# Keys and values first in a linear-attention layer, and zero products on TensorE during the first loads

## The edit

In layer 1, k and v are mixed and projected first, then w's hidden part; the projections of w, r and g, the sum over k r u and its product with v, come between the first spreads and scans, and the silu of g after the scans. The five mixes lie in the order k, v, w, r, g (the rows of maa_w1 and maa_w2 are arranged to match), and the PSUM banks follow. The gathered outputs go to bank 1 and not 3. In attention, the values are projected ahead of the queries. At the start, 44 products of a zeroed tile with itself run on TensorE in turns between the first real ones; the load of the fold weights for q and k is cut in two and that of the first x goes out over two queues. In layer 0's first half ScalarE copies out every second transposed tile in place of three in four, VectorE the rest. `TURNS` has new lists for all four engines (for TensorE, stream 0 is the fold, 1 scores, 2 transposes, 3 values, 4 and 5 the groups, 6 the means, 7 the zero products); only the first lines are shown.

```diff
+IDLE = 44
...
-TURNED_BY_ACT = [i % 4 != 3 for i in range(len(HEADS))]
+TURNED_BY_ACT = [i % 2 == 0 if i < G_HEADS else i % 4 != 3 for i in range(len(HEADS))]
...
     tensor=(
-        (0, 1), (6, 2), (0, 2), (1, 2), (6, 1), (1, 1), (0, 1), (1, 1), (6, 1), (2, 2), (1, 1), (2, 2), (1, 3), (2, 2), (1, 2), (3, 2), (2, 2),
...
+        (7, 17), (6, 1), (7, 8), (6, 1), (7, 4), (0, 1), (7, 3), (0, 1), (7, 2), (1, 1), (7, 4), (0, 1), (7, 1), (6, 1), (7, 5), (6, 1), (1, 1),
+        (0, 1), (1, 1), (4, 1), (1, 1), (2, 1), (1, 1), (2, 3), (1, 3), (2, 2), (1, 2), (4, 1), (2, 2), (1, 1), (3, 2), (2, 2), (4, 1), (2, 2),
...
         early = [m[:, 0].rearrange("p a b c -> p a (b c)") for m in av]
-        tT, tg, hd = ([m[:, i] for m in early] for i in range(3))
+        tT, tg = ([m[:, i] for m in early] for i in range(2))
+
+        hd = [m[:, 0, 0] for m in mix]
...
-            def samples(g, dst, src, signal, swapped=False):
-                for r, o in pairs_of(g, src, swapped):
+            def samples(g, dst, src, signal, swapped=False, halves=slice(0, 2)):
+                for r, o in pairs_of(g, src, swapped)[halves]:
                     sp.dma_start(dst[r, g * PAIRS:(g + 1) * PAIRS, :], o).then_inc(signal, 16)
 
             def weights(dst, lo, hi, signal):
                 sp.dma_start(dst, wts_d[:, lo:hi]).then_inc(signal, 16)
 
-            samples(0, x_n, x, ld_x[0])
+            samples(0, x_n, x, ld_x[0], halves=slice(0, 1))
             weights(wts[:, 0:N_WTS0 - N_FOLD], N_FOLD, N_WTS0, ld_id)
+            weights(fold_w[:, N_QK // 2:N_QK], N_QK // 2, N_QK, ld_qk)
             samples(0, c_n, ctx, ld_ctx[0])
...
             def l0_fold():
-                pe.wait_ge(ld_qk, 16)
+                pe.wait_ge(ld_qk, 32)
...
+            def idle_products():
+
+                pe.wait_ge(idle_p, 1)
+                for _ in range(IDLE):
+                    mm(bank[5][:, 0:P], kvrg[0][:, 0, 0, 0:P], kvrg[0][:, 0, 1, 0:P], start=True, stop=True).then_inc(idle_mm, 1)
+                    yield
...
+                    if u == 1:
+                        pe.wait_ge(idle_mm, IDLE)
...
+                channel_major(g, R[g][1], "Wk", mix[g][:, 0], "rkv_p")
+                yield
+                pe.wait_ge(*at(g, "mix_x", 2))
+                pe.wait_ge(*at(g, "mix_tmp", 3))
+                channel_major(g, R[g][2], "Wv", mix[g][:, 1], "rkv_p")
+                yield
+                pe.wait_ge(*at(g, "mix_x", 3))
+                pe.wait_ge(*at(g, "mix_tmp", 4))
                 for t in range(CT):
-                    last = mm(R[g][2][0:DD, 0:TOK], w("dec_w1", t), mix[g][:, 0, t, :], start=t == 0, stop=t == 1)
+                    last = mm(R[g][3][0:DD, 0:TOK], w("dec_w1", t), mix[g][:, 2, t, :], start=t == 0, stop=t == 1)
                 last.then_inc(on(g, "dech_p"), 1)
                 yield
-                pe.wait_ge(*at(g, "mix_x", 2))
-                pe.wait_ge(*at(g, "mix_tmp", 4))
-                channel_major(g, R[g][0], "Wk", mix[g][:, 1], "rkv_p")
-                yield
-                pe.wait_ge(*at(g, "dech", 1))
-                for o in range(CT):
-                    last = mm(R[g][3][:, o * TOK:(o + 1) * TOK], w("dec_w2")[0:DD, o * P:(o + 1) * P], hd[g][0:DD, :], start=True, stop=True)
-                last.then_inc(on(g, "decw_p"), 1)
-                yield
-                pe.wait_ge(*at(g, "mix_x", 3))
-                pe.wait_ge(*at(g, "mix_tmp", 5))
-                channel_major(g, R[g][1], "Wv", mix[g][:, 2], "rkv_p")
-                yield
-                pe.wait_ge(*at(g, "mix_x", 4))
-                channel_major(g, R[g][2], "Wr", mix[g][:, 3], "rkv_p")
-                yield
-                pe.wait_ge(*at(g, "mix_x", 5))
-                pe.wait_ge(*at(g, "decw", 1))
-                channel_major(g, R[g][3], "Wg", mix[g][:, 4], "rkv_p")
-                yield
-                pe.wait_ge(*at(g, "ruk", 1))
-                for o in range(CT):
-                    last = mm(R[g][0][:, o * TOK:(o + 1) * TOK], w("sum8"), yc[g][:, o, :], start=True, stop=True)
-                last.then_inc(on(g, "ruk_p"), 1)
-                yield
-
                 def spread(k):
-                    pe.wait_ge(*(at(g, "wkv_a", k - 1) if k >= 2 else at(g, "rkv", 3)))
+                    pe.wait_ge(*(at(g, "wkv_a", k - 1) if k >= 2 else at(g, "rkv", 2)))
...
                     spread(k)
                     yield
-                    if k == 1:
+                    if k == 0:
+                        pe.wait_ge(*at(g, "dech", 1))
+                        for o in range(CT):
+                            last = mm(R[g][3][:, o * TOK:(o + 1) * TOK], w("dec_w2")[0:DD, o * P:(o + 1) * P], hd[g][0:DD, :], start=True, stop=True)
+                        last.then_inc(on(g, "decw_p"), 1)
+                        yield
+                    elif k == 1:
+                        pe.wait_ge(*at(g, "mix_x", 4))
+                        pe.wait_ge(*at(g, "mix_tmp", 5))
+                        channel_major(g, R[g][0], "Wr", mix[g][:, 3], "rkv_p")
+                        yield
+                    elif k == 2:
+                        pe.wait_ge(*at(g, "mix_x", 5))
+                        pe.wait_ge(*at(g, "decw", 1))
+                        channel_major(g, R[g][3], "Wg", mix[g][:, 4], "rkv_p")
+                        yield
+                    elif k == 3:
+                        pe.wait_ge(*at(g, "ruk", 1))
+                        for o in range(CT):
+                            last = mm(R[g][0][:, o * TOK:(o + 1) * TOK], w("sum8"), yc[g][:, o, :], start=True, stop=True)
+                        last.then_inc(on(g, "ruk_p"), 1)
+                        yield
+                    elif k == 4:
                         pe.wait_ge(ld_w[2], 16)
                         pe.wait_ge(*at(g, "bonus", 1))
                         channel_major(g, R[g][0], "ca_k", ctxT[g], "ctx_p")
                         yield
-                    elif k == 3:
+                    elif k == 6:
                         pe.wait_ge(*at(g, "ctx_k", 1))
                         values_by_parity(g, R[g][0], "ca_v", ctxT[g], "ctx_p")
                         yield
-                    elif k == 5:
-                        pe.wait_ge(fold_a, 4)
-                        pe.wait_ge(*at(g, "ctx_x", 1))
-                        channel_major(g, R[g][0], "x_k", ctxT[g], "ctx_p")
...
+                act.wait_ge(*at(g, "rkv_p", 1))
+                copy(flat(kT[g]), R[g][1], on(g, "rkv"))
+                yield
+                act.wait_ge(*at(g, "rkv_p", 2))
+                copy(flat(vT[g]), R[g][2], on(g, "rkv"))
+                yield
                 act.wait_ge(*at(g, "dech_p", 1))
-                A(hd[g][0:DD, :], R[g][2][0:DD, 0:TOK], ACT.Tanh).then_inc(on(g, "dech"), 1)
-                yield
-                act.wait_ge(*at(g, "rkv_p", 1))
-                copy(flat(kT[g]), R[g][0], on(g, "rkv"))
+                A(hd[g][0:DD, :], R[g][3][0:DD, 0:TOK], ACT.Tanh).then_inc(on(g, "dech"), 1)
...
-            act.dma_start(fold_w[:, 0:N_QK], wts_d[:, 0:N_QK]).then_inc(ld_qk, 16)
+            act.dma_start(x_n[D0:P, 0:PAIRS, :], x[0:G].rearrange("(p b) l c -> b l p c", b=2)[1]).then_inc(ld_x[0], 16)
+            act.dma_start(fold_w[:, 0:N_QK // 2], wts_d[:, 0:N_QK // 2]).then_inc(ld_qk, 16)
...
+            pool.memset(kvrg[0][:, 0], 0.0).then_inc(idle_p, 1)
...
+                for f, name in enumerate(("maa_k", "maa_v", "maa_w", "maa_r", "maa_g")):
                     dve.wait_ge(*at(g, "mix_p", f + 1))
                     for t in range(CT):
-                        last = V.scalar_tensor_tensor(mix[g][:, f, t, :], R[g][(f + 1) % 4][:, t * TOK:(t + 1) * TOK], col(name, t), sx[g][:, t, :], ALU.add, ALU.mult)
+                        last = V.scalar_tensor_tensor(mix[g][:, f, t, :], R[g][f % 4][:, t * TOK:(t + 1) * TOK], col(name, t), sx[g][:, t, :], ALU.add, ALU.mult)
                     last.then_inc(on(g, "mix_tmp"), 1)
...
+                def ruk():
+                    dve.wait_ge(*at(g, "rkv", 3))
+                    for t in range(CT):
+                        last = V.scalar_tensor_tensor(yc[g][:, t, :], rT[g][:, t, :], col("faaaa", t), kT[g][:, t, :], ALU.mult, ALU.mult)
+                    last.then_inc(on(g, "ruk"), 1)
+
+                def bonus():
+                    dve.wait_ge(*at(g, "ruk_p", 1))
+                    V.tensor_tensor(flat(ybon[g]), R[g][0], flat(vT[g]), ALU.mult).then_inc(on(g, "bonus"), 1)
+
+                def silu():
+                    dve.wait_ge(*at(g, "eg", 1))
+
+                    V.scalar_tensor_tensor(flat(sg[g]), flat(sg[g]), 1.0, R[g][3], ALU.add, ALU.mult).then_inc(on(g, "silu"), 1)
 
                 def outer(k):
+                    if k == 0:
+                        dve.wait_ge(*at(g, "rkv", 2))
...
                     if k + 2 < 8:
                         outer(k + 2)
                         yield
+                    if k < 2:
+                        (ruk, bonus)[k]()
```

(76 more changed lines are left out.)

## The program it belongs to

```python
x = layer0(x, ctx)        # cross attention, 8 heads, over q = Wq xn and k, v = Wkv ctx
# layer 1
xa = ln(x); sx = shifted(xa) - xa
t = tanh((xa + sx * maa_x) @ maa_w1).reshape(B, L, 5, -1)
mw, mk, mv, mr, mg = einsum('blfd,fdc->fblc', t, maa_w2)
xw, xk, xv, xr, xg = (xa + sx * (maa_i + m_i) for i in "wkvrg")
w = exp(-exp(time_decay + tanh(xw @ decay_w1) @ decay_w2))
r, k, v = xr @ Wr.T, xk @ Wk.T, xv @ Wv.T
g = silu(xg @ Wg.T)
for l in range(L):                       # per head, state s of 8 x 8
    a = k[l][:, None] * v[l][None, :]
    out[l] = r[l] @ (faaaa * a + s)
    s = a + w[l][:, None] * s
y = group_norm(out); x = x + (y * g) @ Wo.T
x = x + sigmoid(xr2 @ fWr.T) * (square(relu(xk2 @ fWk.T)) @ fWv.T)
x = layer3(layer2(x))     # self and cross attention, MLP; small cross attention
```

## The kernel as it stood

| | before |
|---|---|
| time, median of 3 runs | 350.46 us (350.35 to 350.94) |
| profiled execution's own time | 351.08 us |
| its span (slowest core) | 349.3 us |
| PE busy | 304.7 us (87%) |
| DVE busy | 218.4 us (63%) |
| ACT busy | 179.6 us (51%) |
| POOL busy | 123.0 us (35%) |
| PE busy in 0 to 8 us | 2.00 us |
| PE busy in 40 to 80 us | 39.84 us |
| PE busy in 200 to 220 us | 20.00 us |

### Its profile

How to read it: one execution, slowest core, us unless ns; L and a number is a source line. 1 busy time by engine, 2 the same in 40 slices (tenths; PEclk the granted TensorE clock), 3 DMA queues, 4 the chain that set the end, 5 groups by cost and what they waited for, 6 DMA issues and landing times.

```text
span 349.3 us, 6455 instructions; the slowest of 8 cores (344.3 to 349.3 us)
## 1 busy us (share of the span) xinstructions
PE 304.7 (87%) x2430; PEld 223.1 (64%) x2430; DVE 218.4 (63%) x489; ACT 179.6 (51%) x488; POOL 123.0 (35%) x128
## 2 busy tenths in 40 slices
PE   2698999999799999999986999976798679797893
PEld 2575676676447777755554678835576557586781
DVE  1456655643756368989765559998758975484103
ACT  2059788877567566636932344426134444363342
POOL 6035644554353734242430430051027711450200
PEclk9999999999999999999998999996999989999998
DMA  8998920000000000000000000000000000000001
GB/s 174 280 286 221 339 65 3 1 2 0 2 0 2 2 2 0 2 0 3 0 3 0 0 2 0 2 2 0 3 0 2 3 0 2 2 0 2 0 0 63
DMA packets 6511, 12.82 MB, mean 37 GB/s; under 512 B 3408, under 2 KB 5584, under 8 KB 5968
## 3 DMA queue, kind: packets, MB, share of 16 engines
q1 hardware_dynamic: 6192, 11.96, 12.2%
q10 hardware_dynamic: 288, 0.44, 0.5%
HBM read 11.87 MB, written 0.52 MB: 35 GB/s over the span
## 4 chain that ended last, share of the span: by engine, by line
PE 66%; DVE 16%; ACT 7%; issue 6%; DMA 2%; SPq 1%; POOL 1%; DVEq 0%; ACTq 0%; POOLq 0%
PE psum L476 10%; PE psum L499 9%; PE psum L517 8%; PE psum L534 6%; PE psum L540 5%; PE psum L788 4%; PE psum L795 3%; PE psum L642 3%; ACT p L883 3%; DVE av L1350 2%; PE psum L470 2%; PE psum L482 2%; DMA fold_w<-in_wts_dram 2%; PE psum L757 2%; PE psum L528 1%
## 5 line engine op out<-in xcount | busy, mean ns | idle before, releaser
L1086 POOL TENSOR_TENSOR p<-p,rs 128x512 f32<-128x512 f32 x64 | 66.5, 1059 | 89.3 <-DVE rs L1250 89.3
L883 ACT ACTIVATE p<-psum,nm 128x256 f32<-128x256 f32 x128 | 59.2, 478 | 21.2 <-DVE nm L1242 16.3
L1242 DVE TENSOR_REDUCE nm<-psum 128x2 f32<-128x512 f32 x64 | 41.7, 679 | 27.8 <-PE psum L476 27.5
L499 PE MATMUL psum<-wts,p 128*128 128x128 f32 x256 | 39.0, 285 | 2.1 <-ACT pt L840 2.1
L499 PEld LDWEIGHTS psum<-wts,p 128*128 128x128 f32 x256 | 28.7, 144 | 16.9 <-issue 12.5
L476 PE MATMUL psum<-c_n,q 64*128 64x256 f32 x128 | 38.1, 424 | 1.2 <-ACT q L865 0.9
L476 PE MATMUL psum<-c_w,q 64*128 64x256 f32 x128 | 37.9, 423 | 0.6 <-ACT p L883 0.5
L840 ACT ACTIVATE pt<-psum 128x512 f32<-128x512 f32 x48 | 28.1, 602 | 19.3 <-PE psum L499 19.2
L517 PE MATMUL psum<-pt,v 128*64 128x256 f32 x256 | 31.6, 386 | 0.0
L476 PEld LDWEIGHTS psum<-c_n,q 64*128 64x128 f32 x128 | 23.2, 199 | 6.3 <-ACT q L865 2.2
L883 ACT ACTIVATION_READ_ACCUMULATOR p<-psum,nm 128x1 f32 x128 | 26.8, 210 | 0.0
(11 more groups left out here) (202 smaller groups left out, 604.9 us busy)
## 6 DMA issues: line engine op xcount, KB each, us to landing
wts<-in_wts_dram SPq DMA_DIRECT2D x1, 3072.0 KB, 19.0
wts<-in_wts_dram SPq DMA_DIRECT2D x1, 2240.0 KB, 16.4
wts<-in_wts_dram SPq DMA_DIRECT2D x1, 1664.0 KB, 8.6
wts<-in_wts_dram SPq DMA_DIRECT2D x1, 1536.0 KB, 10.4
x_n<-in_x_dram SPq DMA_DIRECT2D x4, 128.0 KB, 5.2
c_n<-in_ctx_dram SPq DMA_DIRECT2D x4, 128.0 KB, 4.7
c_w<-in_ctx_dram SPq DMA_DIRECT2D x4, 128.0 KB, 4.9
out_dram<-xh SPq DMA_DIRECT2D x2, 256.0 KB, 2.2
```

What stands on the lines that cost most here:

```text
L499: last = tr(turn_bank(i)[:, kt * C + qt * P:kt * C + (qt + 1) * P], p0[:, i % 4, qt, kt * P:(kt + 1) * P], ident)
L883: last = A(p0[:, i % 4, qt, :], use_banks(u)[e][:, qt * C:(qt + 1) * C], ACT.Exp, bias=nm0[:, i % 8, qt:qt + 1], accum_out=rs0[:, i % 8, q ...
L1086: GT(p, p, rs0[:, i % 8].unsqueeze(2).to_broadcast([P, 2, C]), ALU.mult).then_inc(l0_div, 1)
L1242: V.tensor_reduce(nm0[:, i % 8, :], two(use_banks(u)[e]), AX, ALU.max, negate=True).then_inc(l0_max, 1)
```

## On the chip

Change in run time: +3.9%.

The changed kernel takes 364.4 us (363.66 to 365.1, 4 runs) against 350.7 us on the same chips: ratio 1.0394, 95% interval 1.0364 to 1.0424. It is slower, by 13.7 us. The prediction was 346.3 us.

What follows compares the result with a forecast made beforehand. Two stretches were taken to decide: the start, with TensorE at half rate, and the second group's layer 1, where VectorE waits for TensorE, then is the limit. 350.46 - 2.5 - 2.2 + 0.5 = 346.3 us, range 342.3 to 350.0.

Steps and rivals of the forecast that it cites:

- The early full rate: At the start, zero products bring TensorE to full rate some 8 us earlier: 4 us back, 1 to 2 us cost; term -2.5 us.
- An earlier scan is an earlier end: Second group's layer 1: 4.5 us of projections leave the path ahead of the scans, some 2.3 us enter VectorE's stretch; term -2.2 us.
- The first group's layer 1 costs nothing under a full TensorE: The first group's layer 1 runs under a full TensorE, so its change was counted as nothing.
- The new turns may lose 0.5 us: The new turns may lose some of the gain: term +0.5 us.
- The rival: Full rate no earlier, 44 products delay first scores by 2 us, scans start no earlier: 352.5 us; slower given 0.14.

## Review

### Why the prediction was wrong

The prediction said 346.3 us, 4 us faster; the change made the kernel slower by 13.7 us (364.4 against 350.7 us). The main cause is the new layer 1 with the order of turns made for it and for layer 0: both together, without zero products and with the old order behind them, took 357.9 against 350.3 us, 7.6 us of the loss. With the new order of attention and MLP as well, the kernel took 359.8 us, and with the zero products, which bring a lower clock on four cores, 364.4 us. On the mean of the eight cores, the changed kernel's first scores come 2.4 us later than before, the rest of layer 0 takes 1.0 us more, the second group's way from there to its last scan 2.5 us less, the way on to the addition of Wo's product 3.7 us more, and all behind it 7.2 us more, 4.1 us on the four cores that never show the level of 0.82.

*The early full rate.* Predicted: zero products bring TensorE to full rate some 8 us earlier, which gives back 4 us and costs 1 to 2 us, 2.5 us won in all. The mechanism was right: full rate came near 7 us instead of 26 us, and the first query took 1.06 instead of 2.03 us. Both terms were mis-sized. Ten products of 0.1 to 0.2 us were assumed between real work. Behind the first 17, which took 0.39 us each at half rate, there were 27 more at 0.26 us on the mean, 7.1 us in all, and the idle time of TensorE up to 20 us, which all 44 had to fill, fell only from 9.1 to 1.3 us. With the new start alone the first scores came 2.4 us later, layer 0 took 2.7 us less from there, and the kernel took 349.1 against 350.0 us: 1 us of gain instead of 2.5.

*An earlier scan is an earlier end.* Predicted: 4.5 us of projections leave the path ahead of the second group's scans, 2.3 us of VectorE work enter it, 2.2 us are left. Up to the last scan this came true: with the second group's layer 1 new and the first group's old, the way from the end of layer 0 to the last scan was 2.0 us shorter, in the changed kernel 2.5 us. The step that failed is the silent one, that what is won at the last scan is kept: from there to the addition of Wo's product both took 3.7 us more (18.6 against 14.9 us). One pair of cores, where it was 3.1 us, shows where: 2.0 us of it is VectorE's new order, which masks four tiles of the first group's scores (2.48 us) ahead of the addition of the second group's gathered outputs. An exponential ahead of a square root took 0.5 us more, silu and one more maximum and subtraction ahead of a reciprocal 0.9 us, and transposes ahead of the last group-norm product 0.6 us; 0.8 us came back behind it. Behind Wo the kernel with the second group's layer 1 alone lost 1.6 us more. TensorE ran at its lower level for longer there: on that pair the granted clock was 0.75 instead of 0.96 from 240 to 260 us, and a product of eight took 3.78 instead of 1.99 us. The half rate was in the profile before, at 187 us, and was used in the prediction for the start alone. How much of the loss is the rate and how much the order was not tried apart. The kernel took 355.1 against 350.8 us; of these 4.4 us about 2 are not layer 1's, as the split loads with the old turns made the first scores 1.8 us late.

*The first group's layer 1 costs nothing under a full TensorE.* This failed. With the first group's layer 1 new and the second group's old, and with layer 0's new turns, the kernel took 354.2 against 350.8 us, and layer 0 ended 3.1 us later for the same products: TensorE idled for 2.4 us more and was busy for 0.6 us more, with the value products issued in 23 runs instead of 18. All of it reached the end. Whether the new layer 1 or the new turns beside it made the gaps was not tried apart.

*The new turns may lose 0.5 us.* The order behind layer 1 alone, in the old kernel, took 356.3 against 350.3 us (5.3 us by the ratio of 1.015), and as part of the change about 2 us. The prediction treated the four lists, the largest part of the diff, as a rounding term.

*The rival.* The slower outcome was priced at 352.5 us: TensorE at half rate as long as before, first scores 2 us late, scans that start no earlier. Of its three conditions only the late first scores came true (19.0 against 16.65 us); full rate came early and so did the scans. The time went past it for other reasons.

*What nothing in the prediction foresaw* is the third clock. With the whole change, four cores end at 361 to 363 us and four at 354 to 356 us, and the former are granted 0.82 of full speed from 300 us on. With the zero products left out no core was, and the time was 359.8 us. The Trainium skill, page TensorE: Matmul & The Clock Gate, section Seeing it yourself, tells of a peak-current limit that takes a whole die to 13/16 of the clock once a third core of that die runs dense matmuls. The level agrees (0.81); here it held cores 0 and 1 of one die and 6 and 7 of the other, and left their neighbours at full speed, and in another execution it held only 6 and 7. So this trace does not show that limit as the page tells it, and what calls the level up stays open: the start with zero products alone did not, the order behind layer 1 alone did on four cores from 333 us on, and the combination does from 300 us on.

### What to carry to other kernels

An operation that leaves the path ahead of a stage has to be followed to the next hand-over behind it: ask who waits there, on which engine's queue, and whether the wait lets TensorE's clock fall. Filler products are worth only the idle time that they fill; price one from a product of the same number of columns and instructions, at the rate that holds then, and count all that stand ahead of the first real operation. Stopping them earlier is no sure gain: with 29 instead of 44 the first scores came 2.3 us earlier, but the clock fell again, and layer 0 ended only 0.7 us earlier. In a stretch where TensorE is full, count the pieces into which a new order cuts its work, and price a new order as a change of its own. A part tried "alone" has to leave the other parts as they were, down to the loads; and a difference read on one pair of cores (5.6 us here) is worth a look at all eight (3.3 us).

### What the runs showed that was not expected

- The granted clock has a level of 0.81 beside full and half, in these traces. It appears late (from 300 us in the changed kernel, 333 us with the new last order alone), on pairs of cores, and costs up to 6.3 us on a core (362.7 against 356.4 us).
- Cutting the first loads in two is no gain by itself: with them, the old turns and no zero products, the first scores came at 17.9 instead of 16.1 us (mean of the eight cores), as the first fold waited for its weights until 8.8 us instead of 4.5.
- TensorE's full rate can be lost again at the start: with 29 zero products instead of 44 the granted clock fell to 0.5 at 15 to 17 us on every core, after it had been full from about 5 us.
